# Expert layer of a four-block kernel: silu taken whole on ScalarE, up products issued three experts ahead

### What is the reference?

```python
nx = _rmsnorm(X, g2)
xf = nx.reshape(-1, d)
logits = xf @ Wr.T + expert_bias
rw = softmax(logits)
topw, topi = top_k(rw, 2)
topw = softmax(topw)                        # of the two largest probabilities
combine = sum(one_hot(topi, 8) * topw[..., None], axis=1)
shared = _swiglu(xf, sW1, sW2, sW3)         # silu(x @ w1.T) * (x @ w3.T) @ w2.T
h = silu(einsum('td,efd->etf', xf, eW1)) * einsum('td,efd->etf', xf, eW3)
eo = einsum('etf,edf->etd', h, eW2)
return X + shared + einsum('te,etd->td', combine, eo)
```

### Which lines change?

ScalarE takes Silu instead of a tanh, so VectorE has one product instead of two before each down product, and ScalarE alone releases the gate's bank. The Silu table is loaded behind the router's exponential. The product buffers `hT` are three instead of two. TensorE's order becomes up(0), up(1), up(2), down(0), up(3), down(1) and so on, and the last three down products follow each other. VectorE's order follows it, and its search for the second-best expert stands behind the first two products. The weight of the best expert comes from a tanh of half the difference of the two probabilities and multiplies the difference of the two one-hot rows, to which the second's row is added: one scaling, one product and one sum, instead of an exponential, a sum of one, a reciprocal, three products and a sum.

```diff
@@ buffers
-        hT = [XT[:, NT * (2 + b):NT * (3 + b)] for b in range(2)]
+        hT = [XT[:, NT * (2 + b):NT * (3 + b)] for b in range(3)]
@@ order of the banks
         def up_at(e):
-            return D_at["moe"] + (2 * e - 1 if e else 0)
+            return D_at["moe"] + (e if e < 3 else 2 * e - 2)
         def down_at(e):
-            return D_at["moe"] + min(2 * e + 2, 2 * NE + 1)
+            return D_at["moe"] + min(2 * e + 3, NE + 1 + e)
@@ TensorE
-                        last = T_.matmul(bk[:, P * t:P * (t + 1)], hT[e % 2][:, P * t:P * (t + 1)], w2, start=True, stop=True)
+                        last = T_.matmul(bk[:, P * t:P * (t + 1)], hT[e % 3][:, P * t:P * (t + 1)], w2, start=True, stop=True)
-                for e in range(NE + 2):
-                    if e <= NE:
-                        up(e)
-                    if e >= 1:
-                        down(e - 1)
+                up(0)
+                up(1)
+                for e in range(NE + 1):
+                    if e + 2 <= NE:
+                        up(e + 2)
+                    down(e)
@@ ScalarE
-            def half_tanh(e):
+            def silu(e):
                 act.wait_ge(s_fa, A_at["gate"] + e + 1)
                 if e >= 2:
                     act.wait_ge(s_dd, up_at(e - 2) + 1)
-                A.activation(s1[e % 2][:, SEEN], bank_a(A_at["gate"] + e)[:, SEEN], ACT.Tanh, scale=0.5).then_inc(s_tanh, 1)
+                A.activation(s1[e % 2][:, SEEN], bank_a(A_at["gate"] + e)[:, SEEN], ACT.Silu).then_inc(s_da, 1)
             act.wait_ge(s_er, 1)
             A.activation(gate[:, 1], gate[:, 0], ACT.Exp).then_inc(s_e1, 1)
-            half_tanh(0)
-            half_tanh(1)
+            preload(ACT.Silu)
+            for e in range(3):
+                silu(e)
             act.wait_ge(s_e2, 1)
-            A.activation(pick[:, 5], pick[:, 4], ACT.Exp).then_inc(s_ge, 1)
-            for e in range(2, NE + 1):
-                half_tanh(e)
+            A.activation(pick[:, 5], pick[:, 4], ACT.Tanh, scale=0.5).then_inc(s_ge, 1)
+            for e in range(3, NE + 1):
+                silu(e)
@@ VectorE
-            for part in (OT, hT[0], hT[1], kT):
+            for part in (OT, hT[0], hT[1], hT[2], kT):
                 link(v.memset(part[:, UNSEEN], 0.0))
@@ VectorE
             def gated(e):
-                dve.wait_ge(s_tanh, e + 1)
-                v.scalar_tensor_tensor(s1[e % 2][:, SEEN], s1[e % 2][:, SEEN], 1.0, bank_a(A_at["gate"] + e)[:, SEEN], ALU.add, ALU.mult).then_inc(s_silu, 1)
-                dve.wait_ge(s_silu, e + 1)
-                v.sem_inc(s_da, 1)
+                dve.wait_ge(s_da, A_at["gate"] + e + 1)
                 dve.wait_ge(s_fd, up_at(e) + 1)
-                v.scalar_tensor_tensor(hT[e % 2][:, SEEN], s1[e % 2][:, SEEN], 0.5, bank_d(up_at(e))[:, SEEN], ALU.mult, ALU.mult).then_inc(s_dd, 1)
+                v.tensor_tensor(hT[e % 3][:, SEEN], s1[e % 2][:, SEEN], bank_d(up_at(e))[:, SEEN], ALU.mult).then_inc(s_dd, 1)
@@ VectorE
             gated(0)
-            link(v.tensor_scalar(gate[:, 6], gate[:, 3], -4.0, None, ALU.mult))
-            link(v.tensor_tensor(gate[:, 5], gate[:, 2], gate[:, 6], ALU.add))
+            gated(1)
+            link(v.scalar_tensor_tensor(gate[:, 5], gate[:, 3], -4.0, gate[:, 2], ALU.mult, ALU.add))
             largest(gate[:, 5], pick[:, 3], gate[:, 4])
             v.tensor_tensor(pick[:, 4], pick[:, 3], pick[:, 2], ALU.subtract).then_inc(s_e2, 1)
-            gated(1)
+            link(v.tensor_tensor(gate[:, 6], gate[:, 3], gate[:, 4], ALU.subtract))
+            gated(2)
             dve.wait_ge(s_ge, 1)
-            link(v.tensor_scalar(pick[:, 6], pick[:, 5], 1.0, None, ALU.add))
-            link(v.reciprocal(pick[:, 0], pick[:, 6]))
-            link(v.tensor_tensor(pick[:, 1], pick[:, 5], pick[:, 0], ALU.mult))
-            link(v.tensor_tensor(gate[:, 6], gate[:, 3], over(pick[:, 0]), ALU.mult))
-            link(v.tensor_tensor(gate[:, 7], gate[:, 4], over(pick[:, 1]), ALU.mult))
-            link(v.tensor_tensor(gate[:, 5], gate[:, 6], gate[:, 7], ALU.add))
+            link(v.tensor_scalar(pick[:, 0], pick[:, 5], -0.5, 0.5, ALU.mult, ALU.add))
+            link(v.tensor_tensor(gate[:, 7], gate[:, 6], over(pick[:, 0]), ALU.mult))
+            link(v.tensor_tensor(gate[:, 5], gate[:, 7], gate[:, 4], ALU.add))
@@ VectorE
-            for e in range(NE + 2):
-                if 2 <= e <= NE:
-                    gated(e)
-                if e >= 1:
-                    combine(e - 1)
+            for e in range(NE + 1):
+                combine(e)
+                if e + 3 <= NE:
+                    gated(e + 3)
```

More of the change, by code:

```diff
@@ L366, in four_blocks @@
         l_rise, l_factor = sem("latent_maxima_rise"), sem("latent_early_factor")
-        s_tanh, s_silu, s_tok2, s_er, s_e1, s_e2, s_ge = (sem("half_tanh_ready"), sem("silu_ready"), sem("expert_tokens_ready"), sem("router_logits_ready"), sem("router_exp_ready"),
-                                                 sem("router_gap_ready"), sem("router_gap_exp_ready"))
+        s_tok2, s_er, s_e1, s_e2, s_ge = (sem("expert_tokens_ready"), sem("router_logits_ready"), sem("router_exp_ready"),
+                                          sem("router_gap_ready"), sem("router_gap_tanh_ready"))
         s_xw = sem("window_tokens_ready")
```

### What did one profiled run look like?

The page is one execution under the profiler, slowest core; times in us unless marked ns, Lnnn a source line. Parts: engine busy times, 40 slices in busy tenths (PEclk is TensorE's granted clock), DMA queues, the critical chain, the costliest instruction groups (busy, mean ns, idle before and its releaser), DMA issues.

```text
span 616.3 us, 11834 instructions; the slowest of 8 cores (615.0 to 616.3 us)
## 1 busy us (share of the span) xinstructions
PE 573.9 (93%) x4539; PEld 178.9 (29%) x4543; DVE 415.9 (67%) x903; ACT 513.6 (83%) x599; POOL 41.5 (7%) x58
## 2 busy tenths in 40 slices
PE   1899999999999999999999999999999999988995
PEld 1432223222222122222212222221122244446463
DVE  5880266784648889854478984745889776569734
ACT  2779999999999999999999999999999953513243
POOL 5540100000100000001000000100000010010000
PEclk9999999999999999999999999999999999999999
DMA  8427345321112212112122121111121000000000
GB/s 233 124 75 147 98 125 167 98 65 59 58 50 68 64 55 63 54 54 61 52 55 63 54 61 56 53 52 61 54 63 57 2 2 1 2 0 2 0 4 11
DMA packets 29204, 37.31 MB, mean 61 GB/s; under 512 B 5494, under 2 KB 19062, under 8 KB 29014
## 3 DMA queue, kind: packets, MB, share of 16 engines
q1 hardware_dynamic: 28854, 36.23, 20.6%
q10 hardware_dynamic: 288, 0.26, 0.2%
HBM read 33.00 MB, written 3.47 MB: 59 GB/s over the span
## 4 chain that ended last, share of the span: by engine, by line
PE 53%; ACT 26%; issue 10%; DVE 9%; DMA 1%; POOL 1%; DVEq 0%
ACT ring L1356 24%; PE banks L788 22%; PE banks L763 12%; PE banks L629 3%; PE banks L825 2%; PE banks L853 1%; PE banks L950 1%; PE banks L957 1%; PE banks L951 1%; PE banks L650 1%; DMA ident<-in_ident 1%; DVE XF L2084 1%; PE banks L963 1%; DVE stats L1532 1%; PE banks L838 1%
## 5 line engine op out<-in xcount | busy, mean ns | idle before, releaser
L1356 ACT ACTIVATE ring<-banks 128x1024 f32<-128x1024 f32 x488 | 452.1, 1100 | 11.3 <-PE banks L763 10.5
L788 PE MATMUL banks<-ring,VAUG 128*32 128x512 f32 x1952 | 260.0, 605 | 0.2 <-issue 0.2
L763 PE MATMUL banks<-head_q,head_k 64*128 64x512 bf16 x688 | 113.0, 383 | 8.4 <-ACT ring L1356 5.6
L763 PEld LDWEIGHTS banks<-head_q,head_k 64*128 64x128 bf16 x688 | 27.1, 93 | 124.1 <-ACT ring L1356 98.4
L788 PEld LDWEIGHTS banks<-ring,VAUG 128*32 128x32 f32 x1952 | 38.5, 108 | 81.8 <-issue 68.4
L763 PE MATMUL banks<-head_k 64*128 64x512 bf16 x336 | 57.0, 383 | 3.7 <-ACT ring L1356 2.2
L1893 DVE COPY acc_sb<-banks 128x512 f32<-128x512 f32 x24 | 16.6, 690 | 39.9 <-PE banks L788 39.9
L1506 POOL TENSOR_TENSOR rstd<-spread,minus_half 128x4 f32<-128x4 f32 (+1 forms) x13 | 13.0, 1003 | 420.0 <-DVE spread L1562 309.7
L1375 ACT ACTIVATE ring<-banks 128x640 f32<-128x640 f32 x32 | 20.8, 701 | 20.7 <-PE banks L951 20.7
L1720 DVE TENSOR_REDUCE group_max<-banks 128x1 f32<-128x512 f32 x36 | 24.9, 691 | 16.1 <-PE banks L853 14.9
L763 PEld LDWEIGHTS banks<-head_k 64*128 64x128 bf16 x336 | 13.8, 93 | 59.5 <-ACT ring L1356 48.4
(11 more groups left out here) (329 smaller groups left out, 644.0 us busy)
## 6 DMA issues: line engine op xcount, KB each, us to landing
head_k<-k_parts SPq DMA_DIRECT2D x124, 96.0 KB
head_q<-q_parts SPq DMA_DIRECT2D x84, 48.0 KB
head_k<-k_parts SPq DMA_DIRECT2D x124, 32.0 KB
head_k<-q_parts SPq DMA_DIRECT2D x42, 48.0 KB
eT<-in_table SPq DMA_DIRECT2D x1, 1536.0 KB, 10.7
eT<-in_ew SPq DMA_DIRECT2D x4, 384.0 KB, 4.4
head_q<-q_low SPq DMA_DIRECT2D x84, 16.0 KB
X<-in_x SPq DMA_DIRECT2D x4, 256.0 KB, 6.7
```

The lines of the kernel that those rows point to most:

```text
L763: last = T_.matmul(banks[:, 2 * (m % 3) + y, :], safe_k[b][rows_of, first:first + P], safe_q[b][rows_of, :], start=True, stop=True)
L788: last = T_.matmul(banks[32 * j:32 * (j + 1), 6 + r % 2, part], VAUG[:, tile, h // RUN, first:first + 32], held[j // 2][:, BANK * (j % 2) ...
L1356: A.activation(ring[:, u % RING, 2 * BANK * x_:2 * BANK * (x_ + 1)].rearrange("p (a n) -> p a n", a=2), banks[:, 2 * (m % 3):2 * (m % 3) + ...
```

### How fast was the old version?

| what | us |
|---|---|
| median of three runs (lowest, highest) | 618.07 (617.75, 618.68) |
| the profiled execution, its own time | 618.07 |
| the profiled span of its slowest core (all cores) | 616.3 (615.0 to 616.3) |
| TensorE busy in the whole span | 573.9 (93%) |
| ScalarE busy | 513.6 (83%) |
| VectorE busy | 415.9 (67%) |
| 549.00 to 571.00 us: TensorE, VectorE, ScalarE busy | 18.15, 18.54, 5.62 |
| granted TensorE clock from 540 to 590 us | 1.00 |
| VectorE, one (tanh + 1) * g, 128 x 320 (L2031) | 0.477 |
| VectorE, one half * silu * up, 128 x 320 (L2035) | 0.486 |
| ScalarE, one tanh of 128 x 320 (L1384) | 0.433 |

### What did the forecast say?

TensorE was taken as full in the steady stretch, with the gain at the edges. Ninth down product: 553.15 + 12.3 + 0.3 = 565.8 us instead of 569.80, saving 4.0 to 4.2 us; forecast 613.9 us, range 612.8 to 615.6 us.

### Faster or slower?

Faster: a run takes 0.72% less time than it did.

The changed kernel took 613.94 us (median of 5 runs, 613.47 to 614.35), the kernel before 618.50 us in runs beside it. The ratio is 0.9928 with a 95% interval of 0.9914 to 0.9943, some 4.5 us less. The profiled spans fell from 616.3 to 611.7 us.

What follows compares the result with a forecast made beforehand.

Steps and rivals of the forecast that it cites:

- TensorE full in the steady stretch: Nine experts' steady stretch: TensorE already full at 1.81 us per expert, 0.73 down product plus 1.08 two up products.
- VectorE's loop: Steady stretch: as long as TensorE's period, two gate products of 0.48 and 0.49 us and the combination of 0.86 us.
- a shorter VectorE queue alone: Steady stretch: shortening VectorE's part alone cannot bring the period below what TensorE streams, 1.81 us per expert.
- at the edges: Between first experts and before the last down product: the gain lies in TensorE's waits, filled by up products run ahead.
- The 1.75 us beyond eight periods of 1.81 us: First to ninth down product before: 16.23 us, of which 1.75 us was lost in waits at the edges.
- eight full experts: First to ninth down product before: the 16.23 us counted as eight full experts of 1.81 us plus 1.75 us.
- The first down product: Start of the experts: silu ready near 552.55 us after a 1.28 us table load, down product 0.4 us earlier.
- From first to ninth down product: After the change: eight down products (5.84 us) and six experts' up products (6.48 us), 12.3 us, plus some 0.3 us.
- 0.3 us of bank waits: First to ninth down product: some 0.3 us waiting for bank releases while VectorE searches the second-best expert.
- 4.0 to 4.2: Ninth down product: starts at 565.8 us instead of 569.80, 4.0 to 4.2 us saved.
- what follows: After the ninth down product: warming products, normalisation and window attention start from that point and move with it.
- The other side: ScalarE: Silu and Tanh in different tables, two more 1.28 us loads, 618.5 us or more; slower by over 0.2%: chance 0.02.

### Why was the prediction right in its time and wrong in its cause?

**The time.** 613.9 us was forecast, 613.94 measured, some 4.5 us less than the kernel before. The main cause of the measured gain is that one of VectorE's two products per expert left its queue, since ScalarE now makes the whole silu: between two kernels that differ in this alone (both with the old order and the shorter search and weights), the expert stage shrank from 22.41 to 19.50 us and the time from 618.36 to 615.93 us. With everything changed except the silu, the kernel still took 617.21 us. The edit also lets ScalarE free the gate's bank, but in the steady experts before, TensorE's waits ended with VectorE's second product and not with that bank. That the forecast came within 0.04 us is partly luck: it took some 4.2 us off a time of 618.07 us, while 4.5 us came off 618.50, and errors in its sum cancel, as told below.

**What bounded the stage before.** The prediction called TensorE full in the steady stretch, at 1.81 us per expert, and VectorE's loop "as long". That TensorE was full is wrong, and this is the step that failed; VectorE set the pace. TensorE's 1.81 us held a wait: in it the weight load of each down product stood still for 0.31 us until VectorE's product was there. Fed early, TensorE needs 1.75 us, so the two were close, and the prediction was right that a shorter VectorE queue alone gains little in the steady period. With TensorE's up products cut by a fifth in the kernel before, 0.21 us per expert, the period stayed at 1.81 us and the time at 618.68 against 618.77 us. With the tanh-made silu, VectorE's starts 0.63, 0.41 and 0.77 us apart make up the whole period. The chain of waits had said so before the change: between 560 and 566.5 us it held VectorE's lines and issue time, and no line of TensorE. Of two engines with equal periods one can be waiting for the other, and the rows of TensorE's products alone could not tell.

**Where the gain lay.** The prediction looked for it at the edges, as TensorE waits that up products run ahead would fill. The place was right, the cause was not. The 1.75 us beyond eight periods of 1.81 us stand in the first two gaps between down products (553.57, 556.17, 558.93 us), and they were VectorE at work: the search, the weights and the first combination. The prediction also called what lies between the first and the ninth down product eight full experts; it was eight down products and seven pairs of up products, 13.40 us by its own prices, so TensorE waited 2.83 of the 16.23 us. Running TensorE ahead of a busy VectorE cannot fill such waits: where the order alone was changed, with the tanh-made silu and the shorter search in both kernels, the ninth down product came 1.00 us earlier and the finished residual 0.16 us. With silu on ScalarE and the old order, the third down product comes 7.92 instead of 9.66 us behind the router's product, which is 1.74 of the 2.91 us. Counted to the point where ScalarE takes up the next turned tokens, the parts sum to the 4.56 us: 0.37 for the shorter search and weights, 2.97 for silu on ScalarE, 1.22 for the order on top of both. Without the new silu the same order is worth 0.66 us, of which 0.16 lie inside the stage and the rest behind it, where the fillers then end in time.

**The sum, term by term.** The first down product was put at 553.15 us and came at 553.11: the table load of 1.28 us and silu behind it, as forecast. From first to ninth down product 12.6 us were forecast and 11.98 measured; the term assumed 0.73 us per down product, which was the time of one that had waited for its input (0.67 without), and 0.3 us of bank waits, of which some 0.14 us came (11.98 less eight times 0.67 and six times 1.08). So the ninth down product was 4.71 us earlier, not 4.0 to 4.2. Two terms were missing and nearly cancel. Three down products in a row come 0.67 us apart, but VectorE starts its combinations 0.97 us apart, so the residual is ready 2.53 us behind the ninth down product instead of 1.88: 0.65 us given back. And what follows did not simply move with the down product: before, the 31 fillers between it and the transposes ended last and held ScalarE 0.51 us past its table load (577.28 to 577.79 us); after, they end earlier than the table load does, 0.49 us gained. 4.71 less 0.65 plus 0.49 is 4.55 us, and the spans differ by 4.6.

**The order's share behind the stage.** Fillers start behind the last down product, so they are off the path only if it comes early enough before the last combination. With the old order and the new silu they ended last by 0.44 us; with five of them out, that kernel went from 615.93 to 615.12 us and its hand-over, the distance to ScalarE's next turned tokens, from 25.56 to 25.12 us on the cores at full clock, the same 0.44 us.

**The other side.** The prediction's way to a slower kernel was that ScalarE holds Silu and Tanh in different tables. The trace has no load between them: the tanh stands at 554.86 us between two silus, and the stage's loads are at 550.66 and 563.87 us only. ScalarE takes 0.433 us for a silu of 128 x 320, as for the tanh it replaces. The Trainium skill, "ScalarE: Activation LUTs", section "Step-by-step: what each stage is for", says that the rate does not depend on the function; the two 0.433 us agree. Its section "What ACT_TABLE_LOAD costs" gives 1283 ns for the load and about 1380 ns of drain, 2.66 us in all for a switch. The load agrees at 1.28 us; the drain does not show, since the exponential before the load ends at 550.64 us and the next activation starts at 551.95 us, 1.31 us in all. The measurement decides.

**Open.** With the old order two of eight cores had a granted clock of 0.81 for some microseconds around the last down products, and none with the new order. In one profile each, no run here tells what brought it. On those two cores the hand-over was 26.3 us, and with 26 fillers and no such stretch it was 25.12. So of the 0.8 us between 615.93 and 615.12 us (1.05 to 614.88) only 0.44 us is shown to be the fillers; the rest may be the clock.

### What carries over to other kernels?

When two engines show the same period, take work from one of them alone, or read the chain of waits: the engine whose operations follow each other without waiting for the other is the limit. Here TensorE's gaps hid in its weight loads. Judge a stage by the whole queue of its limiting engine, edges included, not by the steady period: here the period fell by 0.06 us, while nine products fewer on VectorE took 2.9 us off the stage. Work issued ahead pays only once the engine that consumes it has time left, and fillers of fixed number have to be counted again whenever what ends behind them becomes shorter.

### What was not expected of the hardware?

A down product of six passes took 0.73 us from start to start when its first weight load had waited for VectorE, and 0.67 us when it had not (560.78 to 561.51 before, 560.26 to 560.93 after the change). The wait of 0.31 us on the weight load thus cost 0.06 us: a late input costs TensorE time even where the matmuls themselves show no idle time.

A gap between the last product of VectorE and its input stayed unexplained. In the changed kernel the second up product of the ninth expert ends at 563.92 us and VectorE's product starts at 564.38, 0.46 us later, while in the experts before it the gap was 0.11 us (562.17 to 562.28). With narrow up products and the new order it is 0.46 us again (563.47 to 563.93). With the old order and 26 fillers it is 0.11 us (565.57 to 565.68), though a table load follows the last silu there too. So it goes with the new order, and its cause is open. By an estimate it costs 0.16 us at the end of the stage: a combination starts 0.87 us behind its down product where nothing else holds it (562.01 to 562.88), so the one that started at 564.78 could have started 0.87 us behind 563.75.
